# Completing the first 44 graphs' expert rows at tile 103 of 144, and combining them among the last 40 tiles

**Profiler page.** One profiled execution on the slowest core, in us unless ns is written; L12 is line 12 of the kernel. 1 busy time (PEld: TensorE's weight loads), 2 busy tenths in 40 slices (PEclk: granted clock), 3 DMA queues, 4 the chain that ended last, 5 costly groups with the idle time before them and its releaser, 6 DMA issues.

```text
span 642.3 us, 20725 instructions
## 1 busy us (share of the span) xinstructions
PE 571.8 (89%) x4548; PEld 484.7 (75%) x4549; DVE 498.1 (78%) x1858; ACT 446.7 (70%) x1922; POOL 409.8 (64%) x589
## 2 busy tenths in 40 slices
PE   3999999999999999999999789999989999999300
PEld 3887888887887887878887568889878898898300
DVE  4889999998998998989999757666656666666384
ACT  1998999998998988989898725556545566566200
POOL 4223877887777777876877676777646666657400
PEclk9999999999999999999999969999989999999855
DMA  6994000000000000000001212233433333222299
GB/s 187 290 332 136 27 28 27 27 27 28 25 25 27 25 26 26 25 27 19 31 27 48 68 48 67 88 104 105 122 87 90 98 81 84 81 66 67 86 387 319
DMA packets 55832, 56.02 MB, mean 87 GB/s; under 512 B 8623, under 2 KB 45239, under 8 KB 55760
## 3 DMA queue, kind: packets, MB, share of 16 engines
q1 hardware_dynamic: 47056, 38.34, 20.7%
q0 software_dynamic: 8704, 16.93, 8.0%
HBM read 33.00 MB, written 23.28 MB: 88 GB/s over the span
## 4 chain that ended last, share of the span: by engine, by line
PE 63%; issue 9%; DVE 7%; DMA 6%; SPq 6%; ACT 6%; POOL 1%; POOLq 0%; ACTq 0%; DVEq 0%
PE bank L1071 12%; PE bank L1224 8%; PE bank L1079 6%; PE bank L1211 4%; PE bank L1216 4%; PE bank L1213 4%; DMA w_sb<-expert_rows 4%; PE bank L1092 4%; PE bank L1064 4%; PE bank L1240 4%; ACT probs L910 3%; PE bank L1022 2%; SPq L338 2%; PE bank L1168 2%; SPq L339 2%
## 5 line engine op out<-in xcount | busy, mean ns | idle before, releaser
L910 ACT ACTIVATE probs<-bank,neg_max 128x128 f32<-128x128 f32 x512 | 181.7, 373 | 16.1 <-DVE neg_max L698 15.1
L476 POOL DMA_INDIRECT expert_rows<-probs,tile_in x144 | 140.0, 972 | 73.5 <-issue 51.4
L439 POOL DMA_INDIRECT slots<-rows,slot x128 | 131.8, 1030 | 38.7 <-issue 38.1
L1071 PE MATMUL bank<-k_parity,q_pairs 128*128 128x256 f32 x512 | 134.2, 385 | 0.0
L838 DVE TENSOR_TENSOR q_pairs<-q_pairs,bank 128x256 f32<-128x256 f32 x144 | 60.7, 421 | 72.5 <-ACT q_pairs L978 72.0
L978 ACT ACTIVATE q_pairs<-bank 128x256 f32<-128x256 f32 x144 | 55.3, 384 | 85.6 <-PE bank L1216 84.7
L910 ACT ACTIVATION_READ_ACCUMULATOR probs<-bank,neg_max 128x1 f32 x512 | 107.7, 210 | 0.0
L1224 PEld LDWEIGHTS bank<-w_sb,probsT 128*128 128x128 f32 x576 | 87.6, 193 | 12.6 <-issue 0.4
L449 POOL TENSOR_TENSOR rstd<-var_eps,neg_half 128x2 f32<-128x2 f32 x71 | 53.3, 750 | 68.4 <-DVE var_eps L820 68.0
L1071 PEld LDWEIGHTS bank<-k_parity,q_pairs 128*128 128x128 f32 x512 | 88.4, 193 | 7.3 <-issue 0.4
L1224 PE MATMUL bank<-w_sb,probsT 128*128 x576 | 88.9, 278 | 0.0
(11 more groups left out here) (149 smaller groups left out, 1209.4 us busy)
## 6 DMA issues: line engine op xcount, KB each, us to landing
tile_in<-slots SPq DMA_DIRECT2D x144, 65.0 KB, 1.8
w_sb<-expert_rows SPq DMA_DIRECT2D x16, 512.0 KB, 8.2
w_sb<-in_L_ffn_w SPq DMA_DIRECT2D x2, 2048.0 KB, 18.8
out<-x_all SPq DMA_DIRECT2D x16, 256.0 KB, 6.5
expert_rows<-probs,tile_in POOLq DMA_INDIRECT x144, 2.3
slots<-rows,slot POOLq DMA_INDIRECT x128, 2.4
slots<-fill SPq DMA_DIRECT2D x17, 65.0 KB
x_all<-in_x SPq DMA_DIRECT2D x1, 512.0 KB, 4.6
```

The costliest lines, as they stand in the source:

```text
L439: g_.indirect_dma_start(out=xs, out_offset=bass.IndirectOffsetOnAxis(ap=slot[:, at, u, c:c + 1], axis=0), in_=rows[:, ring, c, :], in_offs ...
L476: g_.indirect_dma_start(out=ys, out_offset=bass.IndirectOffsetOnAxis(ap=tile_in[:, u, D + 1:D + 2].bitcast(I32), axis=0), in_=tile_out[:, ...
L910: ex = a.activation(probs[:, k % 2, head, :], score_bank[2 * (k % 2) + h][:, i * P:(i + 1) * P], ACT.Exp, bias=neg_max[:, k % 2, head:head ...
L1071: last = mm(at[:, 2 * j * P:2 * (j + 1) * P], q_pairs[:, k % 2, 2 * h + j, :], k_parity[:, k % 2, :, :].rearrange("p a n -> p (a n)"), sta ...
```

**Timings so far.**

| what | before |
|---|---|
| time, median of 3 runs | 643.27 us (641.17 to 643.49) |
| the profiled execution's own time | 644.06 us |
| its span in the trace | 642.3 us |
| TensorE busy | 571.8 us, 89% of the span |
| VectorE busy | 498.1 us, 78% |
| ScalarE busy | 446.7 us, 70% |
| GpSimd busy | 409.8 us, 64% |
| moved by DMA | 56.02 MB, mean 87 GB/s |

**Task.**

```python
x = x + gnn(layernorm(x), adj)        # 8 heads, masked softmax, per graph
x = x + ffn(layernorm(x))

def ffn(x):
    probs = softmax(x @ gate_w + gate_b)
    top_probs, top_idx = top_k(probs, 2)              # two experts of a node
    top_probs = top_probs / sum(top_probs)
    hidden = silu(x @ w1[e]) * (x @ w2[e])            # 128 -> 256, per expert e
    return sum over both e of top_probs * (hidden @ w3[e])
```

**Change tried.** The list is now made of two snapshots, after 44 and after 52 graphs, so `counts` has 32 entries. Its first 88 tiles begin with the tiles that the first 44 graphs have filled; then come those that the graphs up to 52 have filled besides. Entries 88 to 103 are one tile of every expert, the next one in its region, so that no row of the first 44 graphs is left behind tile 103. The other 40 entries follow. The number of tiles stays 144.

The 11 chunks of these 44 graphs are read, added and stored inside the tile stage. SyncE issues a chunk's read behind the tile loads 119, 121, ..., 139, and its store 14 loads behind its second add. VectorE does one of 22 adds behind each of 22 of the tiles 112 to 143. To place them, VectorE's loop over the tiles ends earlier and SyncE's too, and the rest is unrolled. The read-back ring has 4 places instead of 8 and lies over another buffer. The five chunks that are left go through the stage behind the last tile as before.

```diff
-    PAIRS = 8
+    PAIRS = 4
...
+    DONE = SNAP - 2 * QUAD                # 44 graphs
+    V = 2 * E
+    NTB = NT2 - E
+    NDONE = DONE // CHUNK                 # 11 chunks
+    PAIR_LOAD = {NT1 + E - 1 + RING + 2 * c: c for c in range(NDONE)}
+    SUM_FIRST, SUM_STEPS = NT1 + E + 2 * LAG, NT - NT1 - E - 2 * LAG
+    SUM_AT = {SUM_FIRST + i * SUM_STEPS // (2 * NDONE): i for i in range(2 * NDONE)}
+    PAIR_STORE = {SUM_FIRST + (2 * c + 1) * SUM_STEPS // (2 * NDONE) + RING - 2: c for c in range(NDONE)}
...
-        pair_rows = w12_sb[:, 0:PAIRS * CHUNK * TOPK * D].rearrange(...)
+        pair_rows = no_edge[:, 0:2 * PAIRS * CHUNK * TOPK * D].bitcast(F32).rearrange(...)
...
         # SyncE
-            with sp.Fori(LOADED_FIRST, NT - RING + 1, RING) as t:
+            def load_pairs(c):
+                wait(sp, s["pair_added"], c - PAIRS + 1)
+                sp.dma_start(pair_rows[:, c % PAIRS], ys_v[c]).then_inc(pair_loaded[c % PAIRS], 16)
+
+            def store_chunk(c):
+                sp.wait_ge(s["sum_done"], c + 1)
+                sp.dma_start(out_v[c], xa[:, c * CHUNK:(c + 1) * CHUNK, :]).then_inc(s["out_stored"], 16)
+
+            unrolled = min(PAIR_LOAD) // RING * RING
+            with sp.Fori(LOADED_FIRST, unrolled - RING + 1, RING) as t:
                 for k in range(RING):
                     load_tile(t + k, k, False)
+            stored = 0
+            for t in range(unrolled, NT):
+                load_tile(t, t % RING, False)
+                if t in PAIR_LOAD:
+                    load_pairs(PAIR_LOAD[t])
+                if t in PAIR_STORE:
+                    store_chunk(PAIR_STORE[t])
+                    stored = PAIR_STORE[t] + 1
+            for c in range(stored, NDONE):
+                store_chunk(c)
             for u in range(RING):
                 sp.wait_ge(tile_scattered[u], 16 * (NT // RING))
-            for c in range(min(PAIRS, NCHUNK)):
-                sp.dma_start(pair_rows[:, c % PAIRS], ys_v[c]).then_inc(pair_loaded[c % PAIRS], 16)
-            for c in range(NCHUNK):
-                sp.wait_ge(s["sum_done"], c + 1)
+            for c in range(NDONE, min(NDONE + PAIRS, NCHUNK)):
+                load_pairs(c)
+            for c in range(NDONE, NCHUNK):
                 if c + PAIRS < NCHUNK:
-                    sp.dma_start(pair_rows[:, c % PAIRS], ys_v[c + PAIRS]).then_inc(pair_loaded[c % PAIRS], 16)
-                sp.dma_start(out_v[c], xa[:, c * CHUNK:(c + 1) * CHUNK, :]).then_inc(s["out_stored"], 16)
+                    load_pairs(c + PAIRS)
+                store_chunk(c)
...
         # GpSimd: the list's constants, once, in the graphs' step 4 (six memsets and ten selects)
+                if static(t) and t == QUAD:
+                    list_constants()
...
         # VectorE
+            def sum_chunk(c, part):
+                xc = x_all[:, c * CHUNK * D:(c + 1) * CHUNK * D].rearrange("p (g d) -> p g d", d=D)
+                if part == 0:
+                    dve.wait_ge(pair_loaded[c % PAIRS], 16 * (c // PAIRS + 1))
+                    v.tensor_tensor(pair_sum[:, c % 2], pair_rows[:, c % PAIRS, :, 0:D], pair_rows[:, c % PAIRS, :, D:2 * D],
+                                    ALU.add).then_inc(s["pair_added"], 1)
+                else:
+                    dve.wait_ge(s["pair_added"], c + 1)
+                    v.tensor_tensor(xc, xc, pair_sum[:, c % 2], ALU.add).then_inc(s["sum_done"], 1)
...
             # route_places
+                if not static(t) and at == 1:
+                    v.tensor_tensor(counts[:, 0:E], next_free[:, :], region_base[:, :], ALU.subtract)
...
             # behind_tile
+                if t in SUM_AT:
+                    sum_chunk(SUM_AT[t] // 2, SUM_AT[t] % 2)
-            run_tiles(dve, tile_step, behind_tile, lambda: None)
-            for c in range(NCHUNK):
-                ...
+            run_tiles(dve, tile_step, behind_tile, lambda: None, min(SUM_AT))
+            for c in range(NDONE, NCHUNK):
+                sum_chunk(c, 0)
+                sum_chunk(c, 1)
...
         # TensorE, list 1: 32 entries, two small products more
-                mm(qk_bank[0:E, LIST_COLUMN + 1:LIST_COLUMN + 2], not_behind[:, :], (snap_full if n == 1 else ntiles)[:, :], ...)
+                    mm(at[0:V, 0:1], not_behind[:, :], full[:, :], start=True, stop=True)
+                    mm(at[0:V, 1:2], jumps[:, :], full[:, :], start=True, stop=True)
+                    last = mm(at[0:V, 2:3], sizes[:, :], full[:, :], start=True, stop=True)
```

More of the change, by code:

```diff
@@ L91, in graph_attention_moe @@
     LOADED_FIRST = 4 * RING
+    assert TOPK * DONE * N <= NT1 * P and (TOPK * (G * N) - NT1 * P) // P + E - 1 <= NT2 and DONE % CHUNK == 0
+    assert len(SUM_AT) == 2 * NDONE and max(PAIR_LOAD) < NT and NT1 % CHUNK == 0
     assert NT1 > LOADED_FIRST and SNAP_STEP >= T_LOOP_END and LIST_COLUMN + 2 * NT1 <= 512 and LIST_D < ONE_BANK < TILE_LOOP
@@ L164, in graph_attention_moe @@
         rows = sb("rows", [P, LAP, TOPK, ROW])
-        counts, next_free_i = sb("counts", [P, E]), sb("next_free_i", [P, E], I32)
+        counts, next_free_i = sb("counts", [P, V]), sb("next_free_i", [P, E], I32)
         one = sb("one", [P, 1])
[L168 to L173, removed]
+        not_behind, jumps, sizes = (sb(n, [V, V]) for n in ("not_behind", "jumps", "sizes"))
+        folded, expert_step, jump_base = sb("folded", [V, E]), sb("expert_step", [V, 1]), sb("jump_base", [V, 1])
+        tile_iota, tile_row0 = sb("tile_iota", [V, NT1]), sb("tile_row0", [1, NT1])
+        ntiles_a, ntiles_i = sb("ntiles_a", [V, 1], I32), sb("ntiles_i", [V, 1], I32)
+        full, ntiles, tiles_upto, jump = (sb(n, [V, 1]) for n in ("full", "ntiles", "tiles_upto", "jump"))
+        upto_jump_size, last_tiles = sb("upto_jump_size", [V, 3]), sb("last_tiles", [E, 1])
+        passed, started = sb("passed", [V, NT1]), sb("started", [E, NTB])
+        taken, taken1, taken_rows = sb("taken", [V, 1]), sb("taken1", [E, 1]), sb("taken_rows", [E, 1])
+        left, begun = sb("left", [V, 1]), sb("begun", [V, 1])
         expert_f, row_f = sb("expert_f", [1, NT]), sb("row_f", [1, NT])
@@ L185, in graph_attention_moe @@
         tile_out = probs[:, :, :, :].rearrange("p b h n -> p (b h) n")
-        pair_rows = w12_sb[:, 0:PAIRS * CHUNK * TOPK * D].rearrange("p (r g d) -> p r g d", r=PAIRS, g=CHUNK)
+        pair_rows = no_edge[:, 0:2 * PAIRS * CHUNK * TOPK * D].bitcast(F32).rearrange("p (r g d) -> p r g d", r=PAIRS, g=CHUNK)
         pair_sum = sb("pair_sum", [P, 2, CHUNK, D])
@@ L202, in graph_attention_moe @@
             "counts_done", "free_i_done", "counts_psum", "nt_a", "nt_i", "nt_f", "upto_psum", "upto_done", "jump_done",
-            "left_a", "left_b", "taken_done", "behind_done", "behind_rows", "begun_done",
+            "left_a", "left_b", "taken_done", "behind_done", "behind_rows", "begun_done", "list_zeroed", "list_made", "taken1_done", "ntiles_done", "first_placed",
             "passed_done", "table_psum", "table_f", "table_done", "regions_filled",
@@ L247, in run_steps, with run_tiles @@
                 step(t, t % LAP)
-        def run_tiles(eng, tile_step, behind_tile, list_made):
+        def run_tiles(eng, tile_step, behind_tile, list_made, loop_end=NT):
             last = NT + 3
             start = TILE_LOOP
-            end = start + (NT - 2 - start) // RING * RING
+            end = start + (min(NT - 2, loop_end) - start) // RING * RING
             for t in range(0, start):
@@ L262, in run_tiles @@
                 tile_step(t, t % RING)
+                behind_tile(t)
         def quad_count(t, offset):
@@ L357, in _ @@
             sp.wait_ge(s["table_done"], 4)
-            with sp.Fori(LOADED_FIRST, NT - RING + 1, RING) as t:
+            ys_v = ys[0:TOPK * TOKENS, :].rearrange("(c p g k) d -> c p g (k d)", g=CHUNK, p=P, k=TOPK)
+            out_v = out.rearrange("(c g) n d -> c n g d", g=CHUNK)
+            def load_pairs(c):
[6 more added lines that the diff above has]
+            with sp.Fori(LOADED_FIRST, unrolled - RING + 1, RING) as t:
                 for k in range(RING):
                     load_tile(t + k, k, False)
+            stored = 0
[8 more added lines that the diff above has]
+                store_chunk(c)
             for u in range(RING):
                 sp.wait_ge(tile_scattered[u], 16 * (NT // RING))
-            ys_v = ys[0:TOPK * TOKENS, :].rearrange("(c p g k) d -> c p g (k d)", g=CHUNK, p=P, k=TOPK)
-            out_v = out.rearrange("(c g) n d -> c n g d", g=CHUNK)
-            for c in range(min(PAIRS, NCHUNK)):
-                sp.dma_start(pair_rows[:, c % PAIRS], ys_v[c]).then_inc(pair_loaded[c % PAIRS], 16)
-            for c in range(NCHUNK):
-                sp.wait_ge(s["sum_done"], c + 1)
+            for c in range(NDONE, min(NDONE + PAIRS, NCHUNK)):
+                load_pairs(c)
+            for c in range(NDONE, NCHUNK):
                 if c + PAIRS < NCHUNK:
```

(122 more changed lines are left out.)

**Outcome.** New time over old: 0.9743, so faster.

| what | before | after |
|---|---|---|
| time, median of 4 runs each | 643.38 us (641.17 to 644.10) | 626.16 us (625.54 to 628.10) |
| ratio, with 95% interval | | 0.9743 (0.9711 to 0.9775) |
| the profiled execution's own time and span | 644.06, 642.3 us | 626.17, 624.3 us |
| start of the last scatter to the end of the span | 38.9 us | 16.3 us |
| VectorE's product of tile 111 to that of tile 143 | 48.5 us | 50.6 us |

The change wins 17.2 us; 11 were forecast. The last two rows show where: about 22.7 us are won behind the last scatter, and 2.2 us are lost in the tiles with the early adds. They are read from the start of the last scatter in the chain of waits, and from the starts of VectorE's product `hidden` (one for each tile) in the timeline.

A forecast was written before the change was run, and what follows sets the result against it. The prediction took DMA behind the last tile to bound the kernel's end. Its sum was 643.3 - 19 (shorter end) + 6 (adds) + 1.5 (traffic) + 0.5 (list) = about 632 us, range 625 to 639.

The forecast's parts named there:

- Both large terms of the sum: Stage behind the last tile: 19 us saved; early adds under the last 32 tiles: 6 us lost.
- What bounds the end: Stage behind the last tile: DMA bounds it at 392 GB/s, VectorE's two adds of 0.70 and 0.69 us only end it.
- What the shorter end saves: Stage behind the last tile: five chunks left take 18 or 16 us instead of 36; 19 us saved in the sum.
- What the adds cost: the step that failed: Last 32 tiles: 22 adds of 15.2 us against 11.2 us free make VectorE the limit; about 6 us lost.
- What the traffic costs: Last 32 tiles: the 8.65 MB moved fit in, but tile loads queue behind them; 1.5 us lost.
- The longer list: Tile list and its constants: the added entries cost 0.5 us.
- The strongest way to the other side: Last 32 tiles: TensorE waits out 22 us of traffic besides VectorE's 4 us; about 650 us; slower by over 0.5%: chance 0.06.

**Why the direction was right and the gain was larger than forecast.**

The main cause: 11 of 16 chunks, 8.65 MB of reads and stores, left the stage behind the last tile, which DMA bounds and in which TensorE is idle. From the last scatter to the end the kernel takes 16.3 instead of 38.9 us. With the new order but all 16 chunks behind the last tile it takes 38.5 us there, and 644.41 beside 644.25 us in all; so the moved work is the whole gain and the order only allows it. One chunk costs (38.5 - 16.3) / 11 = 2.0 us of that stage, which is 0.786 MB at about 390 GB/s.

The forecast was 632 us, and 626.16 were measured, near the lower end of its range of 625 to 639. Both large terms of the sum erred to the same side: more was saved than forecast, and the adds cost less.

- **What bounds the end.** It was forecast that the stage behind the last tile is bound by DMA, with VectorE's adds at the end of the chain only. That held: on average over the 11, a chunk taken out gave the time that its bytes take at the 392 GB/s measured in that stage before.
- **What the shorter end saves.** 36 us were to become 16 to 18; they became 14.0, so 21.8 us were saved rather than the 19 of the sum. The first read landed after 3.74 us, not 5.5, and the last store took 2.8 us, not the 5.9 of the kernel before. That store was as short, 642.6 - 639.78 = 2.8 us, with the new order, the read-back ring of 4 and all 16 chunks at the end, so the fewer chunks are not what shortened it. One part was wrong the other way: the fifth chunk's read does not hide under the adds. It waits for the first add to free a place of the ring and stands in the chain with 5.29 us, so that adds and read take 7.4 us there instead of 7.
- **What the adds cost: the step that failed.** The forecast took VectorE's recorded durations, 1.13 us of a tile of 1.48 us and 0.69 us for an add. So 22 adds of 15.2 us met only 11.2 us free in 32 tiles, VectorE was to become the limit, and 6 us were charged. But these operations begin about 0.08 us before the recorded end of the one ahead: from start to start the add takes 0.60 us and the tile's three operations 0.20 + 0.33 + 0.33, so that a tile with an add needs 1.46 us, as long as TensorE's tile. With the early reads and stores left out the adds cost 1.3 us, 49.9 instead of 48.6 us from tile 111 to tile 143. About 0.7 us of it lie at tile 116 and 0.6 at tile 132, where TensorE's own loop over the tiles turns and ends, and next to nothing in the others. Doing each add twice showed that there was no more room than that: 12.1 to 12.6 us more in the same tiles. The overlap could have been seen in VectorE's timeline of the kernel before, where the copy of a tile starts 0.36 us after a product of 0.42 us (start us, us, operation):

```profile
569.80 0.42 DVE L838 TENSOR_TENSOR q_pairs<-q_pairs,bank 128x256 f32<-128x256 f32 x1 [0.48 <-ACT q_pairs L978]
570.16 0.42 DVE L845 COPY probsT<-bank 128x256 f32<-128x256 f32 x1
```

- **What the Trainium skill states on it.** Its page "Vector Engine (DVE) Microarchitecture Reference", section "Measured stream behaviour on trn2", puts an operation on 32-bit integers at 1.0417 ns a column plus about 75 ns after queue overlap. For 512, 256 and 128 columns an estimate from it is 0.61, 0.34 and 0.21 us; the starts in the trace of the changed kernel lie 0.60, 0.33 and 0.20 us apart, with f32, and agree.
- **What the traffic costs.** 1.5 us were put on tile loads that queue behind the reads. Behind tile 112 no wait of TensorE is put down to a tile load, and with the adds left out the traffic cost 0.6 us (49.13 instead of 48.55 us from tile 111 to 143), most of it at tile 132. It did slow the other transfers: a tile's scatter landed after 4.5 instead of 2.3 us. No wait of TensorE is put down to that.
- **The queues, by the skill.** The Trainium skill's page "DMA: Bandwidth & Descriptors", section "Queues, rings and completion order", says that each DMA engine goes round-robin between the queues that have work. The scatters, on a queue of their own, landed 2.2 us later beside reads that took 4.9 us each to land. This fits with it, but the trace does not show in which order the engines took the packets.
- **The longer list.** 0.5 us were put on it; with the order and list alone the ratio to the kernel before was 1.0017 (0.9997 to 1.0036), so it can't be told from nothing.
- **The strongest way to the other side**, TensorE waiting out the moved traffic in full for 650 us, did not come: the DMA engines were 0.80 to 0.84 busy under the tiles and TensorE 18.5 to 19.9 of 20 us.

In the two traces of the kernels before and after the account is: 22.7 us saved behind the last scatter, 2.2 us lost in the tiles 111 to 143, 1.0 us by a later first tile and 1.5 us in the tiles 0 to 111; together 18.0 us of the span. The last two belong to that trace rather than to the change, as far as a single trace of the kernel before can show it: VectorE's product of tile 111 starts at 549.8 us before and at 552.3 us in this trace, but at 549.9 us in a second trace of the changed kernel and at 549.2 to 550.4 us in the five with a part of it left out or doubled. How traffic and adds each lengthen the tile at which TensorE's loop ends, by about half a us, stays open.

**What to carry to other kernels.**

A stage behind the last tile that DMA bounds is worth emptying wherever the results can be complete earlier, and its worth is the bytes moved over the rate of that stage. Before work is put on an engine under a running loop, add up the start-to-start times of its operations that follow each other without a wait, not their recorded durations: four operations of a tile here took 1.46 us where their durations add up to 1.78. Where medians of two kernels differ by less than 1%, look in the traces at whether the difference lies where the edit lies.

**What the runs showed of the hardware that was not expected.**

A wait of TensorE could cost more than its length. Near tile 63 every kernel here has SyncE wait for the stores that fill the spare rows of `slots`, and TensorE for the tile load behind them. In the first trace of the change TensorE waited 3.0 us there. Busy time by stretch (us, busy us and instructions of TensorE, its weight loads, VectorE, ScalarE and GpSimd, granted clock, DMA share, GB/s):

```profile
473.00:476.00 3.00, 0.07 (x1) 0.07 (x2) 0.33 (x1) 0.30 (x1) 1.64 (x2) 1.00 0.25 66
476.00:479.00 3.00, 3.00 (x14) 2.71 (x15) 1.04 (x3) 1.17 (x4) 0.00 (x0) 0.65 0.21 52
```

In the second trace of the same kernel it stood idle for 1.4 us at most in the same stretch:

```profile
473.00:476.00 3.00, 1.63 (x11) 1.21 (x10) 1.04 (x3) 0.90 (x3) 1.94 (x2) 1.00 0.31 88
476.00:479.00 3.00, 3.00 (x23) 2.75 (x22) 1.95 (x6) 1.82 (x6) 0.97 (x1) 1.00 0.25 67
```

After the long wait the granted clock of the next 3 us was 0.65, part of it at 1.2 GHz in place of 2.4, with 14 matmuls recorded instead of 23; after the short one it stayed at 1.00. The two tiles behind the long wait took 2.26 and 2.45 us from first product to first product, behind the short one 1.65 and 1.47. So the tiles 62 to 68 take 14.9 us in one run and 11.7 in the next: of the 3.2 us the longer wait is about half and the two longer tiles are the other half. That is about as much as the early work costs in all.

The length of the wait alone does not decide it. In the kernel before the clock fell to 0.64 behind a wait of 2.4 us. In the kernel without any early reads, adds and stores TensorE also waited 2.4 us there, and the clock kept 1.00:

```profile
473.00:476.00 3.00, 1.89 (x13) 1.67 (x13) 0.69 (x3) 0.69 (x3) 0.94 (x1) 1.00 0.31 88
476.00:479.00 3.00, 3.00 (x24) 2.74 (x22) 1.99 (x7) 1.85 (x7) 1.29 (x2) 1.00 0.28 71
```

What else decides it stays open.
